# A finer interleaving of the up, down and combine matmuls in a mixture-of-experts stage

## What was changed

The loop of TensorE in this stage is given another order; no other engine's program is changed, and no instruction is added or removed. `down` of a unit is issued after the `up` two units later, instead of three units in a row after every third `up`. The two `combine` of a pair are issued one at a time, each ahead of an `up`. `turn` keeps its place in the loop, but comes after a `down`. At the end of the loop the remaining steps are ordered anew.

```diff
             for r in range(UNITS):
-                q, u = divmod(r, 3)
+                if r >= 8 and r % 3 != 1:
+                    combine((r - 8) // 3, (r - 8) % 3)
                 up(r)
                 if r in (10, 19):
                     dispatch(r // 9)
@@
                 if r in (3, 13, 22):
                     turn_tag(r // 10)
-                if q >= 1 and u == 1:
-                    for x in range(3 * (q - 1), 3 * q):
-                        down(x)
-                if q >= 1 and u == 2:
-                    turn(q - 1)
-                if q >= 2 and u == 2:
-                    combine(q - 2, 0)
-                    combine(q - 2, 1)
-            for x in range(UNITS - 3, UNITS):
-                down(x)
+                if r >= 2:
+                    down(r - 2)
+                if r >= 5 and r % 3 == 2:
+                    turn((r - 5) // 3)
+            down(UNITS - 2)
+            down(UNITS - 1)
+            combine(PAIRS0 - 3, 1)
+            turn(PAIRS0 - 1)
             combine(PAIRS0 - 2, 0)
             combine(PAIRS0 - 2, 1)
-            turn(PAIRS0 - 1)
             combine(PAIRS0 - 1, 0)
```

## The computation

```python
def _L0_ffn_ref(x, router_w, w1, w2, w3):
    ...
    topk_probs, topk_idx = jax.lax.top_k(probs, TOP_K)
    ...
    gates = jnp.einsum('nk,nke->ne', topk_probs, onehot)
    h1 = jnp.einsum('nc,ehc->neh', flat, w1)
    h3 = jnp.einsum('nc,ehc->neh', flat, w3)
    h = jax.nn.silu(h1) * h3
    y = jnp.einsum('neh,ech->nec', h, w2)
    out = jnp.einsum('ne,nec->nc', gates, y)
    return out.reshape(B, T, C)
```

## Where the time went without the edit

| what | value |
|---|---|
| median of 3 runs | 629.41 us (629.23 to 632.16) |
| profiled execution, time | 629.41 us |
| profiled execution, span | 627.7 us |
| TensorE matmul busy, whole span | 460.9 us (73%) |
| TensorE busy, 140 to 150 us | 10.00 of 10 us |
| TensorE busy, 170 to 180 us | 10.00 of 10 us |
| GpSimd busy, 170 to 180 us | 10.00 of 10 us |
| VectorE busy, 170 to 180 us | 5.11 of 10 us |
| ScalarE busy, 170 to 180 us | 3.10 of 10 us |
| granted TensorE clock, 98 to 180 us | 1.00 |

### Its profile

One profiled execution on the slowest core, in us unless ns is written; L12 is line 12 of the kernel. 1 busy time (PEld: TensorE's weight loads), 2 busy tenths in 40 slices (PEclk: granted clock), 3 DMA queues, 4 the chain that ended last, 5 costly groups with the idle time before them and its releaser, 6 DMA issues. The chain is left out here.

```text
span 627.7 us, 8738 instructions
## 1 busy us (share of the span) xinstructions
PE 460.9 (73%) x2990; PEld 282.5 (45%) x2990; DVE 405.5 (65%) x1192; ACT 240.9 (38%) x370; POOL 158.3 (25%) x150
## 2 busy tenths in 40 slices
PE   3849248999985798572999777389994869969831
PEld 1648236777872574351443542343362443334410
DVE  2494366854546753587973696687226968877966
ACT  1310336753324740471634884337402414530011
POOL 2000100987873000201000994160001050520000
PEclk9999759999996899686899688669955979989975
DMA  2820003534103300503000000400002010000000
GB/s 83 179 46 0 0 2 98 145 96 124 48 0 100 41 1 0 189 1 94 12 0 1 1 2 2 102 1 1 1 0 79 2 46 2 0 2 1 1 1 17
DMA packets 21678, 23.83 MB, mean 38 GB/s; under 512 B 11349, under 2 KB 16452, under 8 KB 21249
## 3 DMA queue, kind: packets, MB, share of 16 engines
q1 hardware_dynamic: 21632, 23.26, 14.1%
HBM read 19.74 MB, written 0.26 MB: 32 GB/s over the span
## 5 line engine op out<-in xcount | busy, mean ns | idle before, releaser
L660 POOL TENSOR_SCALAR l0f_back<-l0w_iota,l0f_token 128x1024 fp32r<-128x1024 f16 x23 | 65.8, 2879 | 43.5 <-DVE l0f_token L964 36.0
L1496 POOL TENSOR_TENSOR l2c_den<-l2c_far,l2c_den 128x1024 f32<-128x1024 f32 x16 | 37.3, 2375 | 51.6 <-ACT l2c_den L1654 51.6
L985 DVE TENSOR_TENSOR l0f_hid<-l0f_silu,PS 114x512 f32<-114x512 f32 (+1 forms) x36 | 23.9, 664 | 35.8 <-ACT l0f_silu L836 35.8
L2567 DVE SCALAR_TENSOR_TENSOR l3g_ring<-l3g_rows,l3g_ad,l_countT 128x1024 f32<-128x1024 f32 (+1 forms) x36 | 39.0, 1159 | 7.0 <-PE PS L2780 6.5
L174 PE MATMUL PS<-ident,Xn 128*64 128x128 f32 x48 | 11.5, 421 | 31.8 <-DVE Xn L111 31.8
L1505 PE MATMUL PS<-l2c_xp,l2c_wqkv 128*128 128x512 f32 x72 | 33.4, 617 | 0.8 <-ACT l2c_xp L129 0.8
L1088 PE MATMUL PS<-l1c_vrow,l1c_pos_w 112*128 112x256 f32 x112 | 27.0, 404 | 4.6 <-DMA l1c_vrow<-l1c_vimg 4.6
L836 ACT ACTIVATE l0f_silu<-PS 114x512 f32<-114x512 f32 (+1 forms) x36 | 20.8, 579 | 24.4 <-PE PS L734 23.9
L1088 PEld LDWEIGHTS PS<-l1c_vrow,l1c_pos_w 112*128 112x128 f32 x112 | 22.2, 199 | 10.0 <-issue 5.9
L734 PE MATMUL PS<-l0f_xs,l0f_wr 64*114 64x128 f32 (+1 forms) x360 | 25.6, 278 | 0.0
L734 PEld LDWEIGHTS PS<-l0f_xs,l0f_wr 64*114 64x114 f32 (+1 forms) x360 | 22.0, 174 | 4.7 <-issue 4.7
(11 more groups left out here) (648 smaller groups left out, 1114.7 us busy)
## 6 DMA issues: line engine op xcount, KB each, us to landing
l0f_wr<-in_l_w SPq DMA_DIRECT2D x30, 170.5 KB
l0w_w<-in_l_w SPq DMA_DIRECT2D x16, 170.5 KB, 4.5
l0f_w2r<-l0w_w SPq DMA_DIRECT2D x15, 171.0 KB
l3k_edge<-in_edges SPq DMA_DIRECT2D x2, 1024.0 KB
l2c_wqkv<-in_l_wqkv SPq DMA_DIRECT2D x3, 384.0 KB
l0w_w<-in_l_w SPq DMA_DIRECT2D x8, 142.5 KB
l2f_raw<-in_l_w SPq DMA_DIRECT2D x2, 512.0 KB, 6.0
l1c_pos_w<-in_l_pos_w SPq DMA_DIRECT2D x1, 784.0 KB, 5.0
```

The lines of the kernel that those rows point to most:

```text
L660: g.tensor_scalar(back[:, n % 4, :], ew.iota[:], token[:, c, k, at:at + 1], None, ALU.is_equal).then_inc(S("back"), 1)
L985: v.tensor_tensor(hid[0:HP, q % 2, 0:n, 2 * u:2 * u + 2, :].rearrange("p i k f -> p i (k f)"), silu[0:HP, r % 2, 0:n, :], m.PS[0:HP, unit_ ...
L1496: g_.tensor_tensor(den[:, u % R], heads(far, u), den[:, u % R], ALU.subtract).then_inc(S("exponent"), 1)
L2567: v.scalar_tensor_tensor(out=buffer(b, h)[:, part], in0=rows[:, h, part], scalar=ad[:, b, h:h + 1], in1=countT[:, b, part], op0=ALU.is_lt, ...
```

## Expected

TensorE was taken to bound the stage from about 130 us on; 5 to 6.5 us for saturated pairs, plus 0.5 for the first, minus 0.5 to 1 at the end, gave about plus 5.5: 634.5 us, 80% range 629 to 637.5.

## Measured

The kernel now needs 0.73% more time.

Eight runs of each kernel give a median of 636.15 us after the change (634.72 to 637.45) and 631.59 us before (629.23 to 633.3). The ratio is 1.0073, 95% interval 1.005 to 1.0095: slower by 0.7%, some 4.6 us. Every run after is longer than every run before. Three of the eight before are those of the table ahead of the prediction; the other five have a median of 632.79 us, and 15 executions of the same kernel beside the experiments have 632.61, so the size of the loss is known less well than its sign: 3.4 to 4.6 us. The profiled execution of the changed kernel took 635.85 us, span 634.2 us.

The account below looks back on a forecast made before the run.

Parts of the forecast that it names:

- the first pairs: Start of the stage, where ScalarE and VectorE set part of the pace and hide some new starts: 0.5 us added.
- four more starts: Runs per pair go to three up, three down, two combine: 0.15 to 0.2 us per start, 0.6 to 0.8 per pair.
- the saturated part: Eight pairs where TensorE sets the time, 5.65 us each before: the extra starts cost 5 to 6.5 us in all.
- the end: End of the stage, where the last down units follow closer behind their up unit: gives back 0.5 to 1 us.
- the idle time to be won: TensorE's waits over the stage: 2.1 us for hidden units (1.7 at the third), 1.3 ahead of the tag products; small.
- The way to be not slower: Start cost vanishes between up and down; kernel about 628 us. Outcome chances: faster by over 0.5% 0.06, within 0.5% 0.26.

Follow-up runs that it names:

- twice the starts: Each up and each down cut in halves that alternate, same matmuls, against the changed kernel; one run took 650.56 us, a pair 7.36 us.

## Review

### Why the prediction was right

**What bounds the stage.** The prediction said that TensorE sets the time there, with no idle time in a pair of blocks once the first pairs are done (the saturated pairs). That held: in the changed kernel the rows of a pair still follow each other without idle time, at a granted clock of 1.00 throughout the stage, and every kernel with a longer pair had a longer stage. The prediction did not say that GpSimd was just as full before the change: its two instructions per pair took 5.65 us without a gap, as long as TensorE's work on a pair. By these rows a saving on TensorE alone could not have shortened those pairs. After the change GpSimd waits 0.68 us per pair for TensorE.

**The main cause.** The kernel is slower because the change cuts runs of equal matmuls into shorter ones, and TensorE pays about 0.17 us at each start of a run in another tile shape (the part of its array that a matmul uses). The prediction read 0.6 to 0.8 us per pair of blocks from four more starts at 0.15 to 0.2 us. The pair went from 5.65 to 6.34 us, 0.69 more. With the downs alone taken apart (three more starts) it took 6.14 us, with the combines alone (one more) 5.84 us, and with every up and down cut once more (six beyond the changed kernel) 7.36 us. What decides is the tile shape: with the downs computed in the 64-row shape of the ups, the coarse order (three downs in a row, as before) and the fine one (one down at a time) both took 6.67 us per pair, although the fine one has three more starts of a run. That edit also changed how many rows a down reads and made the two blocks of a pair follow each other, but the kernel after shows the same elsewhere: the transpose of `ysb` is followed by a combine, in the same 128*128 shape with other operands, after 0.08 to 0.09 us, which leaves no room for 0.17.

The loads of weights show the cost too. TensorE in the kernel after, weight loads (start us, us, instructions [idle before]):

```profile
163.23 0.42 PEld L749 LDWEIGHTS PS<-l0f_hid,l0f_w2r 114*64 114x64 f32 x8
163.82 0.93 PEld L734 LDWEIGHTS PS<-l0f_xs,l0f_wr 64*114 64x114 f32 x16 [0.17 <-issue]
```

And with the fine order and the downs in the shape of the ups:

```profile
165.80 0.97 PEld L749 LDWEIGHTS PS<-l0f_hid,l0f_w2r 64*128 64x128 f32 x8
166.58 1.05 PEld L734 LDWEIGHTS PS<-l0f_xs,l0f_wr 64*114 64x114 f32 x16
```

In the first case the down's load starts at 163.23 and its first matmul at 163.24, and 0.17 us pass without a load ahead of the next up. In the second the down's load starts at 165.80, ahead of its first matmul at 165.91, and no idle time stands ahead of the next up's loads.

The Trainium skill, "TensorEngine Tiling (Array Packing)", section "Tiling Modes", says that changing the tiling mode, as opposed to the tile, drains TensorE. The traces agree on where the cost lies: between up (64-row tiles) and down (64-column tiles) a switch costs 0.15 to 0.19 us, and with both in 64-row tiles it costs nothing. That what is paid for is a drain, no run here shows.

**The sum.** The prediction put the saturated part at 5 to 6.5 us for eight pairs, the first pairs at 0.5 us, and the end at minus 0.5 to 1. In the traces the first twelve units (four pairs) grew from 27.64 to 28.80 us, 1.2 more; the seven pairs up to the last one from 47.53 to 52.18, 4.65 more or 0.66 per pair; and the stretch from the last pair's first up to the fold matmuls shrank from 10.92 to 10.25 us. The sum is 5.1 us where 5.5 was forecast. Two terms were off and nearly cancelled: the saturated pairs and the end together brought 4.0 us instead of about 5.0 (seven full pairs, while the eighth has one block only and lies in the last stretch), and the first pairs brought 1.2 instead of 0.5, as they hid less of their starts. So the closeness of the sum is in part luck. The forecast of 634.5 is also 0.4 below its own sum, as 629.41 + 5.5 is 634.9. The kernel took 636.15 us, within 629 to 637.5, and 1.65 above the point: the forecast started from 629.41 us, a median of three, and the median of eight before is 631.59.

**The waits.** The prediction called the idle time to be won small and named two that the new order does not shorten. That at the third unit stayed at 1.7 us, and that ahead of the tag products went from 1.3 to 1.5; with the downs alone taken apart it was 0.8. It left out 1.4 us of others (0.5 ahead of a dispatch, 0.9 ahead of the last combine, the latter part of the shorter end) that the new order removed.

**The way to be not slower.** It supposed that a run's start between up and down costs nothing, and that the kernel then takes about 628 us. That is the case that the downs in the 64-row shape made real, and there the fine order did shorten the stage, by 2.0 us. In the kernel as it is, the shapes differ and the case does not arise.

**Another explanation.** The moved combines could have slowed VectorE and GpSimd, which make their operands, and so TensorE. Half of it happened. Groups of VectorE, 100 to 191 us, in the kernel before and in the kernel after (busy us, mean ns of one):

```profile
L977 DVE TENSOR_TENSOR l0f_yhl<-l0f_yg,l0f_yhl 128x128 fp32r<-128x128 f32 x11 | 3.2, 292 | 0.4
```

```profile
L975 DVE TENSOR_TENSOR l0f_yhl<-l0f_yg,l0f_yhl 128x128 fp32r<-128x128 f32 x11 | 9.0, 819 | 0.4
```

The same instructions take 819 ns on the mean instead of 292, and VectorE is busy 54.00 us of the stage instead of 47.39. Yet TensorE waits for nothing of it in a saturated pair. With the combines alone moved, the same instructions took 744 ns and the pair only 5.84 us; with the downs alone taken apart they took 292 ns and the pair 6.14. So it is not what made the pairs longer. Outside the saturated pairs it may have its part in the 0.2 us more ahead of the tag products.

### What to carry to other kernels

Where TensorE is the bound and its work comes in several tile shapes, count the changes of shape in its instruction order: each cost 0.15 to 0.2 us here, as much as about three of the up records (0.054 us each), and a finer interleaving multiplies them. In the rows of the matmuls such a cost has no idle time; it shows in the distance between starts, so compare a long run with a short one of the same matmuls, and look for idle time ahead of the weight loads. Look as well at whether a second engine is as full as TensorE, since a saving on TensorE alone then gives nothing. Finer interleaving is worth trying where the interleaved groups share a tile shape, or where the idle time that it removes is larger than the starts that it adds.

### What was not expected

- A switch of program line, operands and number type within one tile shape showed no cost. In the kernel after, dispatch (fp16, 128*64) and down (fp32, 114*64, also 64-column tiles) even mix. Timeline of TensorE:

```profile
149.46 0.43 PE L749 MATMUL PS<-l0f_hid,l0f_w2r 114*64 114x128 f32 x2
149.67 0.38 PE L688 MATMUL PS<-l0f_hot,l0f_xh 128*64 128x512 f16 x1
149.89 0.60 PE L749 MATMUL PS<-l0f_hid,l0f_w2r 114*64 114x128 f32 x6
```

  A down begins 0.21 us before the last dispatch matmul does.

- VectorE's subtraction into `yhl` went from a mean of 292 to 819 ns with a mere shift in time. At 162.99 us one took 1.12 us, while GpSimd ran a 2.8 us instruction beside it. GpSimd ran beside it before as well: at 165.41 us one took 0.29 us. With the downs alone taken apart the subtraction stayed at 0.29 us, but the copy ahead of it took 1.01. Why the shift matters was not tried.

- The whole kernel does not follow the stage microsecond by microsecond. From the next stage's first transposes to the end, the profiled executions took 434.2 us (before), 435.9 (after), 434.6 (combines alone), 437.4 (downs alone), 438.0 (twice the starts), 436.7 and 436.3 (64-row downs, coarse and fine order), though nothing there was changed. Of the 6.5 us between the two profiled spans, 1.7 come from there, and the 4.6 us between the medians of eight are nearer to the 5.1 us of the stage. In the two shortest the same 1655 matmul records kept TensorE busy for 321.8 and 321.9 us at a granted clock of 0.83, in the other five for 324.1 to 327.1 us at 0.82, so part of the difference goes with TensorE's clock. What moves the clock, and how much of the length it explains, was not settled.
